# Attention and expert routing on one core: scores two batches ahead, the negated maxima laid earlier, four row buffers, the last two batches routed singly

### What is the reference?

```python
x = x + xattn(layernorm(x), ctx, ctx)   # 32 query heads of 8, 8 key/value heads
x = x + ffn(layernorm(x), gate_w, w1, w2, w3)

def xattn(q, k, v):                     # per batch, 128 queries x 128 keys per head
    weights = softmax(einsum('bkgsd,bktd->bkgst', qh, kh) / sqrt(8))
    return einsum('bkgst,bktd->bkgsd', weights, vh)

def ffn(x, gate_w, w1, w2, w3):         # 8 experts, the best 2 of each token
    w, idx = top_k(softmax(x @ gate_w.T), 2)
    w = w / w.sum()
    return sum of w * ((silu(x @ w1[e].T) * (x @ w3[e].T)) @ w2[e].T) over the 2 experts
```

### What was edited?

Scores run two whole batches ahead: in step i, `score_group` works on batch i + 2 at all eight places. The negated maxima of batch i + 1 are split at the start of VectorE's step i, turned at place 1 of TensorE's step and copied at place 2 of ScalarE's, so that `q_transpose(i + 4)`, which uses the same bank, now comes after them. `stack_q`, `write_q`, `q_residual2` and the other query steps run one batch further ahead, with four query buffers. `rows` has four buffers in place of two (two pairs), and `normal2` waits only for the scatter of the pair before the last. `root_rows` moves from steps 2 and 6 to steps 1 and 5, its first group to VectorE. The last two batches are routed one by one (`UNITS`). In the body 5 pieces of the weights are split in steps 2 to 7, and 12 on ScalarE in the last three steps. `logits` moves from place 7 of a step to place 0 of the next.

```diff
-XR, KR, VR, QR = 8, 4, 3, 3
+XR, KR, VR, QR = 8, 4, 3, 4
+UNITS = [(b, b + 2) for b in range(0, B - 2, 2)] + [(B - 2, B - 1), (B - 1, B)]
-SPLIT, EARLY = 512, 11
+SPLIT, EARLY, BY_POOL = 512, 5, 8
-        rows = sb1("rows", [P, 2, TOPK, RW])
+        rows = sb1("rows", [P, 4, TOPK, RW])
...
@@ SyncE, one step
+                if 0 <= i + 1 < B:
+                    lay_neg(i + 1)
...
-                if i % 2 == 1 and i >= 3:
+                if i + 4 < B:
+                    write_q(i + 4)
+                if i % 2 == 1 and 3 <= i < B:
                     copy_rows((i - 3) // 2)
-                if 0 <= i + 3 < B:
-                    write_q(i + 3)
-                if 0 <= i + 1 < B:
-                    lay_neg(i + 1)
...
@@ GpSimd, one step
-                if i == 2 or i == 6:
-                    root_rows(3 + i // 6)
-                if 1 <= i <= EARLY:
-                    split_lo(i - 1)
-                if -3 < i and i + 3 < B:
-                    q_residual2(i + 3)
+                if i == 1 or i == 5:
+                    root_rows(3 + i // 5)
+                if 3 <= i < 3 + EARLY:
+                    split_lo(i - 3)
...
+                if i + 4 < B:
+                    q_residual2(i + 4)
...
@@ TensorE, one step
                     if 0 <= i < B:
                         e_products(i, k)
-                    if k == 0 and 0 <= i + 3 < B:
-                        q_transpose(i + 3)
-                    if k < 4 and 0 <= i + 1 < B:
-                        score_group(i + 1, k + 4)
-                    if k >= 4 and 0 <= i + 2 < B:
-                        score_group(i + 2, k - 4)
+                    if k == 0 and unit >= 0:
+                        logits(unit)
+                    if 0 <= i + 2 < B:
+                        score_group(i + 2, k)
                     if k == 1 and 0 <= i - 1 < B:
                         pv(i - 1, 1)
+                    if k == 1 and 0 <= i + 1 < B:
+                        neg_transpose(i + 1, (i - 5) // 2 if i % 2 == 1 else -1)
+                    if k == 2 and 3 <= i + 4 < B:
+                        q_transpose(i + 4, -1)
...
@@ ScalarE, normal2
-                if p >= 1:
-                    act.wait_ge(rows_out, 64 * p)
-                    act.wait_ge(xT2_ready, p)
+                if 2 <= p < LAST:
+                    act.wait_ge(rows_out[p % 2], rows_gone(p - 2))
+                    act.wait_ge(xT2_ready, p - 1)
...
@@ VectorE, after the body
+            read_logits(LAST - 2)
+            choose(LAST - 2)
+            mark(LAST - 2)
+            normalise(B - 1, 0)
+            normalise(B - 1, 1)
+            weigh(LAST - 2)
+            place(LAST - 2)
+            stats2(B - 1)
+            guess_unit(LAST)
+            dve.wait_ge(guess2, 2 * LAST + 2)
+            root(rs2, mv2, B - 1, B, 0, root3)
```

382 lines of the change are left out of this document (225 added, 157 removed).

### What does the profiler show before the change?

The page is one execution under the profiler, slowest core; times in us unless marked ns, Lnnn a source line. Parts: engine busy times, 40 slices in busy tenths (PEclk is TensorE's granted clock), DMA queues, the critical chain, the costliest instruction groups (busy, mean ns, idle before and its releaser), DMA issues.

```text
span 509.1 us, 8472 instructions
## 1 busy us (share of the span) xinstructions
PE 373.1 (73%) x2236; PEld 260.5 (51%) x2258; DVE 236.9 (47%) x674; ACT 195.2 (38%) x393; POOL 179.2 (35%) x313
## 2 busy tenths in 40 slices
PE   0058838787386666786812199999999999999990
PEld 0044415344243433343202078888888888888870
DVE  8276746766267485666163823232323323232320
ACT  3216626564265555354555122322223232323220
POOL 8501143360745444162452212323323232323231
PEclk9997978878699999779655599999999999999996
DMA  5657837777377766441212403332333323233211
GB/s 200 153 111 184 202 125 202 169 215 171 84 206 189 211 182 197 75 125 56 77 52 76 132 21 53 54 52 52 51 52 46 57 43 53 49 52 52 41 22 21
DMA packets 47581, 52.98 MB, mean 104 GB/s; under 512 B 18624, under 2 KB 40256, under 8 KB 47552
## 3 DMA queue, kind: packets, MB, share of 16 engines
q1 hardware_dynamic: 39248, 42.00, 31.7%
q0 software_dynamic: 7152, 9.34, 11.7%
q10 hardware_dynamic: 1152, 1.29, 0.8%
HBM read 32.66 MB, written 17.47 MB: 98 GB/s over the span
## 4 chain that ended last, share of the span: by engine, by line
PE 56%; DMA 13%; DVE 12%; issue 7%; POOL 6%; ACT 3%; SPq 1%; another core or an unknown queue 0%; ACTq 0%; DVEq 0%; POOLq 0%
PE bank L672 22%; PE bank L690 13%; DMA qst<-negT 7%; PE bank L567 5%; DMA slots_d<-rows,slot 4%; PE bank L682 3%; PE bank L554 3%; DVE negm L933 3%; PE bank L531 3%; POOL slots_d L419 3%; PE bank L528 2%; PE bank L660 2%; DVE wlo L1004 2%; PE bank L596 1%; DMA qst<-qparts_d 1%
## 5 line engine op out<-in xcount | busy, mean ns | idle before, releaser
L933 DVE TENSOR_REDUCE negm<-bank 128x4 f32<-128x512 f32 x128 | 85.6, 678 | 66.2 <-PE bank L531 65.9
L496 POOL DMA_INDIRECT out_rows<-ys,meta x39 | 60.8, 1560 | 156.1 <-DVE ys L1159 150.2
L731 ACT ACTIVATE prob<-bank 128x512 f32<-128x512 f32 x128 | 76.1, 597 | 74.9 <-PE bank L554 55.1
L1152 DVE TENSOR_TENSOR gat<-bank,sil 128x512 f32<-128x512 f32 x39 | 27.0, 691 | 112.1 <-PE bank L672 112.1
L690 PE MATMUL bank<-w,gT 128*128 x312 | 73.9, 380 | 0.8 <-ACT gT L857 0.8
L554 PE MATMUL bank<-qst,kst 128*128 128x512 bf16 x107 | 45.7, 433 | 28.0 <-DMA qst<-negT 24.9
L851 ACT ACTIVATE sil<-bank 128x512 f32<-128x512 f32 x39 | 23.3, 598 | 105.8 <-PE bank L672 105.8
L672 PE MATMUL bank<-whi,xhi 128*128 x156 | 60.1, 467 | 1.2 <-ACT xhi L845 1.2
L690 PEld LDWEIGHTS bank<-w,gT 128*128 128x128 f32 x312 | 56.3, 190 | 7.1 <-issue 1.0
L531 PEld LDWEIGHTS bank<-kst,qst 125*128 125x128 bf16 x512 | 43.8, 107 | 28.9 <-issue 8.8
L531 PE MATMUL bank<-kst,qst 125*128 125x128 bf16 x512 | 54.6, 236 | 0.2
(11 more groups left out here) (124 smaller groups left out, 495.3 us busy)
## 6 DMA issues: line engine op xcount, KB each, us to landing
xs<-slots_d SPq DMA_DIRECT2D x39, 129.0 KB, 2.1
w<-in_w1T SPq DMA_DIRECT2D x8, 512.0 KB, 5.3
w<-in_w3T SPq DMA_DIRECT2D x8, 512.0 KB, 6.0
w<-in_w2T SPq DMA_DIRECT2D x8, 512.0 KB, 6.8
qparts_d<-qp SPq DMA_DIRECT2D x16, 192.0 KB, 2.8
qst<-qparts_d SPq DMA_DIRECT2D x16, 192.0 KB
xin<-in_x SPq DMA_DIRECT2D x16, 128.0 KB, 4.6
qst<-qparts_d SPq DMA_DIRECT2D x16, 128.0 KB
```

Of the source, the lines that this page charges most:

```text
L496: pool.indirect_dma_start(out, IndirectOffsetOnAxis(ap=meta[:, r4, 0:1].bitcast(I32), axis=0), ys[:, r4, :], None, compute_op=ALU.add).the ...
L731: act.activation(prob[:, k, :], ps_e[k % 2][:, :], ACT.Exp, scale=SCALE).then_inc(exp_done, 1)
L933: dve.tensor_reduce(negm[:, b % 2, g * G:(g + 1) * G], ps_s[(8 * b + g) % 3][:, :].rearrange("p (h t) -> p h t", h=G), AX.X, ALU.max, nega ...
L1152: dve.tensor_tensor(gat[:, u, :], ps_h3[u][:, :], sil, ALU.mult).then_inc(g_done, 1)
```

### How fast was the old version?

| | |
|---|---|
| time, median of 3 runs | 512.97 us (511.78 to 512.97) |
| time of the profiled execution | 511.24 us |
| its span (first to last instruction) | 509.1 us |
| mean granted TensorE clock | 0.887 |
| start of the first `e_products` | 38.79 us |
| start of the expert stage's first matmul L672 | 291.72 us |

### Faster or slower?

| | before | changed |
|---|---|---|
| median of the four runs of each | 512.97 us (511.78 to 519.84) | 498.3 us (492.06 to 502.8) |
| profiled execution, its span | 511.24, 509.1 us | 502.8, 501.0 us |
| first weight load for a key product | 37.90 us | 45.43 us |
| P of pairs 0 to 6 | 100.05, 127.57, 159.94, 186.49, 216.07, 238.97, 259.50 | 104.20, 131.99, 159.47, 185.57, 210.30, 236.35, 258.75 |
| first matmul of the expert stage | 291.72 us | 283.09 us |

A forecast was written before the change was run, and what follows sets the result against it. TensorE's waits for late negated maxima, and the line from `place` to `place`, bound the kernel. Gains of 9.8 - 0.7 + 7.4 + 1.5 + 4.6 - 0.3 + 8.9 = 31.2 us gave 481 us, range 464 to 498.

The forecast's parts named there:

- the forecast's own 472 to 491: Whole kernel: range if loops take 24 to 26.5 us and tail and prologue hold within 3; chance 58%.
- the clock's case: Body and tail: rival that TensorE's clock falls or transfers stretch, 12 to 18 us more, 493 to 499; chance 22%.
- the prediction's own signs of being wrong: A loop under 23 or over 27 us, body scores waiting for queries, or first key product moved over 3 us.
- The extra for step 5: Loop with step 5: `root_rows` delays `add_res` and VectorE's `stats2`, adding 3.2 us for a loop of 28.2.
- I take 0 for all this and keep 3 us to either side: Prologue: longer clearing and four more score groups, against a moved root and a saved wait, net 0 us.
- The ordinary ones average 1.8 us, so 14.8 us go: First key product to pair 0's `place`: earlier maxima remove the 9.4 us wait and three ordinary ones.
- The term of 9.6 us for the even half: Ordinary loop, end of `logits` to end of `place`: VectorE's 8.5 us busy plus 1.1 for gaps and first scores.
- Pair 5: Loop behind pair 5: 15.4 us to `logits`, 1 for weight pieces, 6.8 for a ScalarE-bound step without scores; 23.2 in all.
- Take away the wait for the scatter's DMA: Ordinary loop: four row buffers let `normal2` start 9.2 us behind the end of `place`, before 11.1 with the wait.
- Tail: End of pair 5's `place` to first expert matmul: 43.8 us in place of 52.75, a gain of 8.9.
- The loop closes sooner: Loops: rival that `place` comes earlier or only VectorE's step counts; loops 20 to 22 us, total 456 to 466; chance 13%.
- the case of SyncE's queue: SyncE's queue: rival that `lay_neg` delays what stands behind it and batches wait for queries; slower, up to 545 us; chance 5%.

The follow-up runs named there:

- the first two experiments: Two casts put back behind the guess in the changed kernel, 500.49 us; the same casts moved ahead of the statistics in the kernel before, 517.61 us.
- d_neg_act: Changed kernel with the DMA of the negated maxima issued by ScalarE, right behind their copy, in place of SyncE: 503.91 us, ratio 0.9787 to the kernel before.
- e_rows_last: Changed kernel with `root_rows` of steps 1 and 5 put behind `add_res` on GpSimd: 502.88 us, ratio 0.9789 to the kernel before.
- a_casts_back: Changed kernel with VectorE's two small prologue casts put back behind the guess of batches 1 to 3: 500.49 us, ratio 0.9693 to the kernel before.
- after_third: The changed kernel itself, unedited, timed again in the third set: 504.12 us, ratio 0.9694 to the kernel before.
- i_fill_two: Changed kernel with one more overwritten matmul of 512 columns in each of the eight score groups: 502.98 us, ratio 0.9752 to the kernel before.
- j_fill_none: Changed kernel with no overwritten filler matmuls in the score groups: 504.04 us, ratio 0.9774 to the kernel before.

### Why was the prediction right, and where it was off?

**The direction was right; the size was not, and the range held in part by luck.** With the ratio, 0.9627 x 512.97 = 493.8 us: inside 464 to 498, but outside the forecast's own 472 to 491, in the part that was added for the clock's case. The median of all four, 498.3, lies just beyond it. Two of the prediction's own signs of being wrong came up: the second loop took 27.5 us (over 27), and the first weight load for a key product moved by 7.5 us (over 3).

**The mechanism stood inside the loops.** The maxima ceased to bound a loop behind pair 1, `normal2` came 9.1 to 9.3 us behind P in pairs 0 to 4 and waited for the root, and the expert stage kept its length. The extra for step 5 held: a 3.57 us wait of VectorE for `add_res` at 120.41 (forecast 3.2). In step 1 the same wait was 4.54 us (forecast 5). The gain in the profile, though, is 8.6 us up to the expert stage and not 31.2: from the first weight load to P of pair 5 10.2 us went where 22.3 were forecast, the tail gave 6.0 and the prologue took 7.5. So 25 us less of waiting for the maxima brought P of pair 5 10.2 us nearer. The missing 22.6 are four sizes:

| term | forecast | measured | missing |
|---|---|---|---|
| prologue, to the first weight load for a key product | 0, 3 to either side | 37.90 to 45.43 | 7.5 |
| from there to P of pair 0 | 52.4 (51.5 + 0.9) | 58.8 | 6.4 |
| P of pair 0 to P of pair 5 | 28.2, 25, 25, 25, 23.2 | 27.8, 27.5, 26.1, 24.7, 26.1 | 5.8 |
| tail, to the first expert matmul | 43.8 | 46.7 | 2.9 |

(The 0.9 is what lay before between that weight load, 37.90, and the matmul of the earlier trace rows. The record of the changed kernel's very first key product is missing, so the load is the mark.)

**Prologue.** The step that failed is "I take 0 for all this and keep 3 us to either side". The sum had the longer clearing and the additional score groups, but not the two casts, which the diff moves to ahead of the statistics and which cost 0.22 us each in the old place. Behind GpSimd's clearing they take 5.99 us, and 4.6 us of this reach the first scores, 3.7 the first weight load; the first two experiments show it from both sides. The Trainium skill ("SBUF — State Buffer", section "Who interferes with whom") has it that a copy or cast of VectorE in a two-port mode and a GpSimd instruction share a port pair, which whoever comes first holds for its whole length, while a two-input operation does not wait for a GpSimd instruction that only writes. The trace agrees: the casts end 0.1 to 0.2 us behind the clearing in two kernels, and the 1.23 us TENSOR_TENSOR at 7.56 ran beside it. That rule spoke against this edit and was not weighed. With the casts back the first scores came at 25.50, as before (25.68), though the longer clearing then held another VectorE instruction for 3.12 us. The other 3.1 us by which the first weight load is late lie between the first scores and the first weight load (12.2 us before, 15.4 now): four more score groups, for which the sum had 2.7 against a wait of some 2 that did not go away (3.26 us for the maxima at 45.43, 2.61 before).

**First stretch.** "The ordinary ones average 1.8 us, so 14.8 us go": they came back as waits of 0.42, 4.54, 0.91, 3.84 and 1.27 us of the weight loads, 11.0 in all, at 5.0 to 6.9 us from issue to use in place of 3. `lay_neg` is issued right behind the step's `stack_q` now. I had made the order of the queue a rival and priced only a wait in it, not a longer landing; and the landing is no matter of the queue, since it stayed at 6.3 to 7.5 us from ScalarE's (`d_neg_act`). There the earlier issue made this stretch 2.5 us shorter, and 3.5 us went in `e_rows_last`, 2.4 of them beside a higher clock; but the same program's stretch differs by 2.4 us between two sets, so how the 6.4 us split stays open.

**Loops.** The term of 9.6 us for the even half was mis-sized: 11.6, 11.5, 11.4 and 11.4 us were measured up to pair 3, 9.5 in pair 4. VectorE waits 2.0 us in it for scores that stand behind `pv`. I had taken its busy time and no wait, and the busy time from batch 10, which stood at the full clock. Here are two ordinary even halves of one program, `a_casts_back` (length, busy time and count of PE, PEld, DVE, ACT, POOL, granted clock, DMA share, GB/s):

```profile
143.61:153.65 10.04, 9.49 (x91) 5.06 (x90) 8.74 (x34) 7.12 (x15) 1.72 (x4) 1.00 0.78 195
169.67:181.25 11.58, 11.03 (x92) 5.52 (x90) 8.53 (x32) 7.12 (x15) 1.72 (x4) 0.86 0.63 161
```

VectorE does the same work in both and waits 0.8 us for scores in the first and 3.3 in the second. In the changed kernel the four even halves up to pair 3 stood at 0.85 to 0.88, and pair 4's, with 9.5 us, at 1.00. So 1.5 us of the 1.8 by which the term was short go with the half clock, an estimate of some 6 us over four of them.

Pair 5 had P to `logits` of 16.6 and an even half of 9.5, 26.1 in all against 23.2. Here too the clock goes with the length: the same half takes 9.5 us at 0.51, 8.2 at 0.83 (`after_third`) and 6.9 at 1.00 (`i_fill_two`, `j_fill_none`), where the forecast has 6.8. So the order of work in it was right, and the clock was left out.

**Four row buffers.** "Take away the wait for the scatter's DMA" was worth 0.8 us a pair at `normal2` and nothing at P; in the tail, where the prediction didn't count them separately, 7.2 us.

**Tail.** The last unit's ranks came 31.2 us behind P of pair 5 (forecast 28.1), and from them to the expert stage 15.5 (forecast 15.7). TensorE was at half clock there, as the stretch from 251 to 283 us of the changed kernel shows (columns as above):

```profile
251.00:283.00 32.00, 9.33 (x45) 6.00 (x45) 24.80 (x101) 11.46 (x26) 12.61 (x26) 0.50 0.32 104
```

Three groups of it (the turned outputs, `logits` and `pv`) took 1.12, 1.88 and 1.94 us where the same groups take 0.60, 1.06 and 1.06 at full clock, 2.2 us more together; that this is the cause was not tested. The kernel before also stood at 0.50 there, from 259.6 to 291.6 us, so the half clock is not new in the tail.

**Rivals.** The time lies where the clock's rival put it (493 to 499), and its mechanism was there in part. The mean clock did not fall: 0.887 before, 0.892 changed (from 40 to 100, 100 to 160 and 160 to 235 us 0.84, 0.83 and 0.91 before and 0.89, 0.83 and 0.85 in the changed kernel). But more of the half clock lies on the path. The chain of work that ended last holds `pv` and `logits` (L597, L630, eight matmuls each) at either level:

```profile
146.22 1.87 PE bank L630 x8
...
173.10 1.06 PE bank L630 x8
175.25 1.87 PE bank L597 x8
```

Ten such groups up to P of pair 5 take 1.5 to 1.9 us there, 8.0 us more in all than at the full clock (1.00 and 1.06); before there are six, with 4.7 us. These are estimates from one trace each; no run raises the clock alone. By the Trainium skill's rule of cold bursts ("TensorE: Matmul & The Clock Gate", section "HAM oscillation — how this bites in real kernels") this was the likelier case; here the half clock was granted in part of every stretch, before and after alike. "The loop closes sooner" was right that an earlier `place` shortens them (21 to 24 us in four of five), and wrong that this change brings it. No batch waited for its queries in the body, so the case of SyncE's queue did not come up.

### What carries over to other kernels?

Find the loop's line and price both halves: the half that only carries "an engine's busy time" needs its waits as well, and the instruction that closes the line belongs as early in its engine's order as its inputs allow. Moving `place` past two maxima and the statistics gave 14.7 us (part of it beside a higher clock), while four buffers gave nothing in the body and 7.2 us in the tail.

Cost an instruction that is moved by what runs at its new place on other engines, not by its row at the old one; and cost a small DMA by a row that had the same transfers issued just ahead of it, on whatever queue.

Note the clock at which a row was taken before it becomes a term: this term of 9.6 us came from a batch at the full clock. And an experiment that raises the clock by more work measures both together; a total that stays put does not show that either is free.

### What did the runs show of the hardware?

Two VectorE casts of 128 x 128 from f32 to bf16, 0.22 us each when alone, took 5.99 and 5.92 us beside a GpSimd clearing that ended at 14.60, and 1.85 and 1.78 us where it ended at 11.20. A TENSOR_SCALAR of 128 x 3, 0.16 us when alone, took 3.12 us beside the clearing that ended at 14.60 (`a_casts_back`).

The DMA of the negated maxima (3 rows x 32 x 128) was used 2.9 to 3.4 us after its issue in the kernel before, where `stack_q` was issued 7 us or more ahead. It was used 5.0 to 6.9 us after it in the changed kernel, where `stack_q` was issued 2.4 to 3.0 us ahead on the same queue, and 6.3 to 7.5 us after it in `d_neg_act`, where it was issued on another queue.

The same two programs gave ratios of 0.9627, 0.9694 and 0.9836 in three sets, with intervals of the first and the last that don't meet. A change of 1% needs its partner in the same set.
